# Head rows stacked by transfers instead of matmuls, and the order of a round changed, in a four-layer conditioned sequence kernel

**Profile.** How to read it: one execution, slowest core, us unless ns; L and a number is a source line. 1 busy time by engine, 2 the same in 40 slices (tenths; PEclk the granted TensorE clock), 3 DMA queues, 4 the chain that set the end, 5 groups by cost and what they waited for, 6 DMA issues and landing times.

```text
span 1943.7 us, 35013 instructions
## 1 busy us (share of the span) xinstructions
PE 1696.0 (87%) x14072; PEld 1444.6 (74%) x14072; DVE 1048.0 (54%) x2215; ACT 868.6 (45%) x1692; POOL 295.4 (15%) x673
## 2 busy tenths in 40 slices
PE   5988888888887888889898989999988799999998
PEld 4746666667666767677777778777777699999998
DVE  2256766667566765566556666655556542242222
ACT  1155455554455445444545653444554443343332
POOL 2032333334443343000000000000000000000000
PEclk9688999999999898899999988999999799999999
DMA  9200000000001100000000110000001430200001
GB/s 238 82 2 9 8 7 8 2 8 7 30 4 48 35 8 2 7 7 7 8 29 12 51 38 20 20 12 12 19 20 54 137 84 10 71 10 10 16 28 31
DMA packets 40877, 58.99 MB, mean 30 GB/s; under 512 B 5000, under 2 KB 34595, under 8 KB 40720
## 3 DMA queue, kind: packets, MB, share of 16 engines
q1 hardware_dynamic: 40720, 56.77, 10.6%
HBM read 48.88 MB, written 7.48 MB: 29 GB/s over the span
## 4 chain that ended last, share of the span: by engine, by line
PE 58%; DVE 20%; ACT 11%; issue 8%; POOL 1%; DMA 1%; POOLq 0%; SPq 0%; DVEq 0%; ACTq 0%
PE bank L443 19%; PE bank L771 13%; PE bank L745 4%; PE bank L647 4%; ACT pT L1376 4%; DVE mx L1753 3%; PE bank L462 3%; PE bank L682 3%; PE bank L716 2%; DVE g_lo L1802 2%; ACT g_hi L1390 2%; DVE inv L1759 2%; PE bank L430 2%; ACT gf L1390 2%; PE bank L701 2%
## 5 line engine op out<-in xcount | busy, mean ns | idle before, releaser
L1802 DVE TENSOR_TENSOR g_lo<-gf,g_hi 128x512 fp32r<-128x512 f32 (+1 forms) x240 | 155.5, 658 | 340.7 <-ACT gf L1390 340.6
L1390 ACT ACTIVATE g_hi<-bank 128x512 fp32r<-128x512 f32 (+1 forms) x240 | 133.7, 557 | 372.3 <-PE bank L443 371.0
L1753 DVE TENSOR_REDUCE mx<-bank 128x2 f32<-128x512 f32 x384 | 243.8, 680 | 36.0 <-PE bank L682 36.0
L1376 ACT ACTIVATE pT<-bank 128x512 f32<-128x512 f32 x384 | 197.5, 618 | 47.1 <-PE bank L701 46.5
L1141 POOL TENSOR_TENSOR rstd<-var_eps,mhalf 128x2 f32<-128x2 f32 x48 | 37.8, 788 | 933.2 <-DVE var_eps L1711 933.2
L771 PE MATMUL bank<-w_hi,g_hi 128*128 128x288 f32 x576 | 173.7, 302 | 0.0
L771 PE MATMUL bank<-w_lo,g_hi 128*128 128x288 f32 x576 | 173.7, 302 | 0.0
L771 PE MATMUL bank<-w_hi,g_lo 128*128 128x288 f32 x576 | 173.1, 301 | 0.0
L1359 ACT ACTIVATE stack_q<-bank 119x512 fp32r<-119x512 f32 x96 | 57.3, 597 | 257.5 <-PE bank L647 257.3
L682 PE MATMUL bank<-stack_k,stack_q 54*128 54x256 f32 x768 | 101.5, 334 | 55.1 <-ACT stack_q L1359 36.9
L443 PE MATMUL bank<-h_hi,w_hi 128*128 128x256 f32 x432 | 137.9, 319 | 0.0
(11 more groups left out here) (319 smaller groups left out, 4696.9 us busy)
## 6 DMA issues: line engine op xcount, KB each, us to landing
gates<-gate_rows SPq DMA_DIRECT2D x72, 144.0 KB, 3.3
w_raw<-in_L_cond_w SPq DMA_DIRECT2D x3, 1296.0 KB
w_raw<-in_L_cond_w SPq DMA_DIRECT2D x3, 1152.0 KB
x_raw<-in_L_cond_w SPq DMA_DIRECT2D x2, 1296.0 KB
x<-in_x SPq DMA_DIRECT2D x1, 2304.0 KB, 17.2
x_raw<-in_L_cond_w SPq DMA_DIRECT2D x2, 1152.0 KB
out_x<-x SPq DMA_DIRECT2D x8, 288.0 KB, 2.4
wrot<-in_L_cond_W SPq DMA_DIRECT2D x1, 2268.0 KB
```

The lines of the kernel that those rows point to most:

```text
L1376: nc.scalar.activation(pT[:, g % 2, h % HG, :], d.t[:, :], ACT.Exp, scale=SCALE).then_inc(d.drained, 1)
L1390: last = nc.scalar.activation(dst[:, 2 * k:2 * k + n, :].rearrange("p m s -> p (m s)"), d.t[:, 0:n * S], ACT.Gelu_apprx_tanh)
L1753: v.tensor_reduce(mx[:, hd, p, :], d.t[:, :].rearrange("p (j s) -> p j s", j=TT), AX.X, ALU.max, negate=True)\
L1802: v.tensor_tensor(lo, f, f32(hi), ALU.subtract).then_inc(g_ready, 1)
```

**Timings so far.**

| | before |
|---|---|
| median of 3 runs | 1948.45 us (1946.4 to 1952.27) |
| the profiled execution, time | 1945.5 us |
| its span | 1943.7 us |
| PE busy | 1696.0 us (87%), 14072 matmuls |
| VectorE (DVE) busy | 1048.0 us (54%) |
| ScalarE (ACT) busy | 868.6 us (45%) |
| GpSimd (POOL) busy | 295.4 us (15%) |
| mean granted TensorE clock | 0.947 of full speed |
| mean DMA traffic | 30 GB/s |

**Reference program.**

```python
def layer(x, c, ...):                       # layers 0, 1, and the attention of 3
    sh1, sc1, g1, sh2, sc2, g2 = split(silu(c) @ W_ada + b_ada, 6)
    h = layernorm(x) * (1 + sc1) + sh1
    q, k, v = split_heads(h @ W_qkv + b_qkv)
    o = softmax(q @ k.T * 18 ** -0.5) @ v
    x = x + g1 * (o @ W_proj + b_proj)
    h = layernorm(x) * (1 + sc2) + sh2
    return x + g2 * (gelu(h @ W_fc1 + b_fc1) @ W_fc2 + b_fc2)
# layer 2: U = qr(P).Q (288x64); R = expm(A(silu(c) @ W.T + b)) (64x64, skew A)
#   x = x + ((x @ U) @ R - x @ U) @ U.T
# layer 3: mlp replaced by
#   cw = softmax over the top 2 of h @ w_gate;  moe = sum_e cw[e] * mlp_e(h);  x = x + g2 * moe
```

**Modification.**

`put`, `stacked` and the placing matrix go. The columns of `W_qkv` are rearranged once for each layer by 14 transfers from DRAM to DRAM, so that group k of the projection yields head pairs k, k + 3 and k + 6. High and low parts of q and k go to a buffer `qk`, and 18 transfers a unit (`stack_heads`), issued by SyncE, copy rows from `qk` to `stack` in SBUF; the row of ones beside k is written once by GpSimd. All three groups of the projection are now done in the preceding round. `project` stands ahead of the second half of fc2; the first layer norm of unit r + 2 is done in round r; ScalarE and VectorE do their parts in the new order, Householder steps included, and the rotation lags by 13 rounds rather than 14. In MIX the fc1 of the next entry runs one step further ahead. The diff, cut to its core:

```diff
...
+ROT_LAG = 13
...
         area_at = top[0]
-        stack_q = sb("stack_q", [P, HP, S], F32R)
-        stack_k = sb("stack_k", [P, HP, S], F32R)
+        stack = sb("stack", [P, 2, HP, S], F32R)
...
-        qk_hi = sb("qk_hi", [QK_ROWS, 2, 2 * S], F32R)
-        qk_lo = sb("qk_lo", [QK_ROWS, 2, 2 * S], F32R)
+        qk = sb("qk", [QK_ROWS, 4, 3, S], F32R)
...
+        def arrange_qkv(eng, l):
+
+            for of, to in ((qkv_w[l], qkv_dram[l, 0:C, :]), (row(qkv_b[l]), qkv_dram[l, C:C + 1, :])):
+                of_pairs, to_pairs = [ap[:, 0:2 * C].rearrange("r (g x c) -> r g x c", g=2, c=2 * D) for ap in (of, to)]
+                for j in range(3):
+                    n = len(range(3 * j, min(3 * j + 3, HP)))
+                    for g in range(2):
+                        eng.dma_start(to_pairs[:, g, j::3, :], of_pairs[:, g, 3 * j:3 * j + n, :]).then_inc(qkv_out[l], 16)
+                eng.dma_start(to[:, 2 * C:3 * C], of[:, 2 * C:3 * C]).then_inc(qkv_out[l], 16)
+
         def units_of(r):
...
+
+        def qk_rows(k):
+
+            return 2 * D * len(range(k, HP, 3))
...
                 for g in range(2):
-                    a_ = (2 * k + g) * QK_ROWS
-                    b_ = a_ + QK_ROWS
-                    last = split_mm(d.t[0:b_ - a_, g * S:(g + 1) * S], weight(wqkv_hi, wqkv_lo, wqkv_c, a_, b_), h_of(0))
+                    a_ = C * g + k * QK_ROWS
+                    last = split_mm(d.t[0:rows, g * S:(g + 1) * S], weight(wqkv_hi, wqkv_lo, wqkv_c, a_, a_ + rows), h_of(0))
                 last.then_inc(d.filled, 1)
...
-                if p % 2 == 0:
-                    for k in (p // 2, 4 + p // 2):
-                        empty(pe, ring(u, f"pl{k}"))
+                if p % 3 == 0:
+                    pe.wait_ge(stack_in[p // 3], 16 * 6 * (u + 1))
...
@@ -843,35 +844,24 @@
                 mlp = m is not None
                 rot = rotated_in(r)
                 if t is not None:
-                    put(t, 0)
-                    put(t, 4)
                     scores(t, 0)
                     scores(t, 1)
                     beside(r, 0)
-                    put(t, 1)
-                    put(t, 5)
                     scores(t, 2)
-                    put(t, 2)
-                    by_feature(t, 2)
                     scores(t, 3)
-                    beside(r, 1)
                 if m is not None:
                     ln_transposes(m, 1)
                 if t is not None:
-                    put(t, 6)
-                    put(t, 3)
                     scores(t, 4)
-                    put(t, 7)
                     scores(t, 5)
                 if m is not None:
                     if m >= 2 * NB:
                         gate(m)
                     layer_fc1(m, 0)
-                if t is not None:
+                    layer_fc1(m, 1)
+                if t is not None:
+                    beside(r, 1)
                     scores(t, 6)
-                if mlp:
-                    layer_fc1(m, 1)
-                if t is not None:
                     scores(t, 7)
                 if mlp:
                     layer_fc1(m, 2)
...
+                if n is not None:
+                    ln_transposes(n, 0)
                 if t is not None:
                     scores_T(t, 0)
...
@@ -893,13 +885,12 @@
                     scores_T(t, 3)
                     beside(r, 3)
                     attend(t, 0)
-                if t is not None:
                     scores_T(t, 4)
                     scores_T(t, 5)
+                if n is not None:
+                    by_feature(n, 0)
+                if t is not None:
                     attend(t, 1)
-                if n is not None:
-                    ln_transposes(n, 0)
-                if t is not None:
                     scores_T(t, 6)
                     scores_T(t, 7)
                 if rot is not None:
...
                     attend(t, 2)
                     beside(r, 4)
                     attend(t, 3)
-                if n is not None:
-                    by_feature(n, 0)
-                if rot is not None:
-                    rotate(rot, "rot")
-                if t is not None:
                     row_sums(t)
                 if n is not None:
                     by_feature(n, 1)
-                    values(n)
+                if rot is not None:
+                    rotate(rot, "rot")
                 if t is not None:
                     beside(r, 5)
                     spread_sums(t)
+                if n is not None:
+                    by_feature(n, 2)
+                    values(n)
+                if t is not None:
+                    project(t)
                 if mlp and r < NU:
                     layer_fc2(m, 1)
-                if t is not None:
-                    project(t)
-
+
+            def mix_fc1(i, k):
+                e, b = MIX[i]
+                ws = sets[e % 2]
+                tok = slice(S * b, S * (b + 1))
+                if k == 0:
+                    if b == 0:
+                        pe.wait_ge(w_lo["w1"], 2 * (3 + e))
+                    pe.wait_ge(m_in[b], 48)
+                fc1(mix_key(i), k, (ws.w1_hi, ws.w1_lo, ws.w1_c),
+                    ([m_hi[:, q, tok] for q in range(2)], [m_lo[:, q, tok] for q in range(2)], m_c[:, tok]))
+
+            mix_fc1(1, 0)
             for i, (e, b) in enumerate(MIX):
                 ws = sets[e % 2]
-                after = MIX[i + 1] if i + 1 < len(MIX) else None
                 pe.wait_ge(w_lo["w2"], 2 * (3 + e))
                 ds = [fill(mix_key(i), f"fc2_{j}") for j in range(TT)]
                 for k in range(5):
@@ -936,16 +937,9 @@
...
-                            if b2 == 0:
-                                pe.wait_ge(w_lo["w1"], 2 * (3 + e2))
-                            pe.wait_ge(m_in[b2], 48)
-                        fc1(mix_key(i + 1), k, (nx.w1_hi, nx.w1_lo, nx.w1_c),
-                            ([m_hi[:, q, tok] for q in range(2)], [m_lo[:, q, tok] for q in range(2)], m_c[:, tok]))
+                    i2, k2 = (i + 1, k + 1) if k < 4 else (i + 2, 0)
+                    if i2 < len(MIX):
+                        mix_fc1(i2, k2)
         @block.sync
...
             def load_qkv(l):
-                load_with_bias("qkv", wqkv_raw, wqkv_c_raw, qkv_w[l], qkv_b[l])
+                sp.wait_ge(qkv_out[l], 16 * N_QKV_PARTS)
+                load_with_bias("qkv", wqkv_raw, wqkv_c_raw, qkv_dram[l, 0:C, :], qkv_dram[l, C, :])
+
+            def stack_heads(u):
+
+
+                for k in range(3):
+                    empty(sp, ring(u, f"qk{k}"))
+                for i in range(3):
+                    n = len(range(3 * i, min(3 * i + 3, HP)))
+                    for hd in range(2):
+                        first = D * (2 * i + hd)
+                        for part, kinds in enumerate((slice(0, 3, 2), slice(0, 4, 3), slice(1, 3, 1))):
+                            to = BROW * hd + D * part
+                            sp.dma_start(f32(stack[to:to + D, :, 3 * i:3 * i + n, :]),
+                                         f32(qk[first:first + D, kinds, 0:n, :])).then_inc(stack_in[i], 16)
             def load_wp(l):
...
                     skew_rows(32 * (r - 1) + 16, min(32 * r, RD - 1))
+                if r in (3, NB + 3):
+                    arrange_qkv(sp, r // NB + 1)
                 if m in (NB - 1, 2 * NB - 1):
                     full(sp, ring(m, "fc1_4"))
                     load_w1(layer_of(m) + 1, w1_raw, w1_c_raw)
+                if n is not None:
+                    stack_heads(n)
+                if m in (NB - 1, 2 * NB - 1):
...
             for i in range(MAX_SQ):
                 last = nc.gpsimd.memset(thr[:, i:i + 1], float(2 ** i))
             last.then_inc(side_clear, 1)
+            full(pool, ring(("ada", 0), "g1"))
+            nc.gpsimd.tensor_copy(stack[0:BROW + HR + 1, 1, :, :].rearrange("r p s -> r (p s)"),
+                                  k_row[0:BROW + HR + 1, 0:1].broadcast_to([BROW + HR + 1, HP * S])).then_inc(k_ones, 1)
...
             def qk_high(u, k):
+                if k == 0:
+                    for i in range(3):
+                        wait(act, stack_in[i], 16 * 6 * u)
                 d = ring(u, f"qk{k}")
                 full(act, d)
-                nc.scalar.activation(qk_hi[:, k % 2, :], d.t[0:QK_ROWS, :], ACT.Copy).then_inc(qk_hi_ready, 1)
-
-            def stacked(u, k):
-                d = ring(u, f"pl{k}")
-                full(act, d)
-                dst = (stack_q if k < 4 else stack_k)[0:BROW + HR + 1, 2 * (k % 4):2 * (k % 4) + 2, :].rearrange("r p s -> r (p s)")
-                src = d.t[0:BROW + HR + 1, :]
-                if k < 4:
-                    nc.scalar.activation(dst, src, ACT.Copy).then_inc(d.drained, 1)
-                else:
-                    nc.scalar.activation(dst, src, ACT.Identity, bias=k_row[0:BROW + HR + 1, 0:1], scale=1.0).then_inc(d.drained, 1)
+                rows = qk_rows(k)
```

(134 more changed lines are left out.)

25 lines of the change are left out of this document (10 added, 15 removed).

**Outcome.** The kernel now needs 4.1% more time.

| | before | after |
|---|---|---|
| median | 1950.4 us (4 runs) | 2030.8 us (4 runs, 2024.7 to 2034.2) |
| ratio | | 1.041, 95% interval 1.0388 to 1.0433 |
| the profiled execution's span | 1943.7 us | 2022.9 us |
| PE busy | 1696.0 us | 1665.0 us |
| mean granted TensorE clock | 0.947 | 0.882 |

The account below looks back on a forecast made before the run. The prediction took TensorE (PE) as setting the rounds and summed 1948 - 131 (matmuls, waits) + 36 (maxima) - 24 (projection) + 12 (transfers) + 12 (start) - 10 (MIX) = 1843 us, range 1790 to 1905.

Parts of the forecast that it names:

- The gain from the placing matmuls: Head of each round: removing 768 placing matmuls and the scores' waits for stacked copies saves at most 131 us together.
- 94 us of matmuls: In the rounds: 768 placing matmuls removed, four taking 0.49 us in the chain, so 94 us saved.
- 37 us of waits: Before the scores: PE's waits for the stacked copies go, 36.9 us saved.
- the very first: Rounds from 84 to 1480 us: PE, busy 1210.8 of 1396 us, sets the rounds, with 185 us of gaps.
- the allowance of 36 us: Head of the round: VectorE's eight pairs of maxima follow with little between, costing 1.5 us a round, 36 us.
- A further 24 us: Projection moved into the stretch where PE waits for the exponentials: about 1 us a round back, 24 us.
- The transfers, sized at 12 us: Stacking, 18 a unit: first third lands in time, the rest under the first scores; 12 us for rounds otherwise.
- The strongest counter-case: Small-partition transfers land late, 5 us in every round (120 us), start 25 us later: about 1964 us; slower 0.06.
- A start 12 us later: Kernel start: weight columns go through DRAM before loading, in pieces of 144 bytes; an estimate of 12 us later.
- MIX was to give 10 us: MIX, with fc1 a step further ahead: about 10 us saved.

**Why the prediction of a gain was wrong.**

The prediction was 1843 us, between 1790 and 1905; the kernel took 2030.8 us, 4.1% more than before.

**The main cause of the loss, which the sum had no term for.** The Householder steps, laid between the attention and MLP work of the first eleven rounds, hold up queues that run in order. With all but one step left out, the kernel before takes 1857.2 us and the kernel after 1857.0 us; with all 64 steps they take 1946.0 and 2030.8 us. The steps cost 89 us in the old order and 174 in the new. In each step PE spreads a row, ScalarE copies it, VectorE takes a dot product of the copy, GpSimd makes a factor, VectorE updates the rows, and PE takes the next. Over ten rounds VectorE waited 148.4 us in all for ScalarE's copy, up to 7.3 us at once, where it had been 58.4 us. Work that PE needed next stood behind that wait: `tmp`, which frees a bank of fc2, and `o_lo`, the normalised output for the projection. In the old order `tmp` stood right behind the dot product; in the new one the four operations that split the layer norm came between. With ScalarE's copy moved ahead of one projection copy, and `tmp` moved ahead of the dot product and the splitting, the kernel took 1972.2 us, VectorE's wait for the copy fell to 75.7 us, and PE's waits for `tmp` and `o_lo` in those rounds fell from 59.8 to 4.3 us. That shows the mechanism for about 58 of the 85 us, the two moves together; the other 27 were not traced to single places. The prediction did not mention the steps, and so put their new places at nothing without a reason. The Trainium skill, DVE: scalar operands, raw-bit mode, write accounting and state across instructions, section 5, says that "The DVE's queue is one in-order queue"; the 7.32 us of idle time before the dot product, with ready work behind it, agree.

The steps account for the loss, not for the missing gain. Without them the change, forecast to give 105 us, gives nothing: the rounds are 25 us longer in the new kernel, and MIX and the start give 21 of that back.

**The gain from the placing matmuls was sized from PE's busy time: wrong.** The prediction took PE as the bound, since it was busy in 1210.8 of 1396 us, and put 94 us of matmuls and 37 us of waits down as a gain, less 36 us that VectorE's maxima would take back. Left out altogether after the first unit in the old order, the stacking is worth 18 us (1927.7 against 1946.0). The matmuls' time lay largely under chains of other engines: without them PE waited 59.1 us for the Householder row instead of 26.6, 41.2 us for the normalised input `xn` instead of 13.9, and 25.1 us for `h_c`, the split layer norm, instead of 2.5. The step that failed is the very first, that TensorE sets the rounds; the allowance of 36 us had the right direction and was about 77 us too small. A further 24 us were to come from projection work moved to where PE waits for the exponentials; those waits were 10.9 us in all before and 2.0 after, so that term could not have been had.

**The transfers, sized at 12 us, cost 50.** With all later transfers left out the new order takes 1980.6 us against 2030.8. The issue took 0.78 us apiece (median) and not the 0.58 us of the small transfers of before, and in the round read the twelfth landed 12.8 us behind the last low part. The prediction had the right place, the groups behind the first, and believed that they would land under the first scores; eight matmuls of the scores take 0.74 us in the chain of before. Yet the 94.3 us of PE's wait for the transfers is not their price either: 50 us of it could be had back, the rest turned into waits for VectorE. Nor would the matmuls have been cheaper in the new order: put back there, they gave 2027.0 us. The strongest counter-case, 120 us by late transfers and a late start, had the right sign of the result, a part of its cause with too large a price, and not the main one. The Trainium skill, DMA: Bandwidth & Descriptors, Anatomy of one DMA, gives about 2.0 us of fixed cost for one transfer issued by GpSimd; here, issued by SyncE, the rows of maxima took 1.8 us to land (median), which is near it, and the price in this case came from 18 of them in a row.

**The start and MIX.** A start 12 us later was forecast; the first mark came 4.2 us earlier, at 102.6 us. MIX was to give 10 us; the stretch from the last mark to the end, MIX included, gave 19.7, and in it the 24 waits of fc2 for its bank, 21.5 us, are gone.

**The clock.** The sum left it at its old level. TensorE has two levels, 1.2 and 2.4 GHz. In the new order without the transfers, the stretch from 873.4 to 882.05 us, in which PE waited for VectorE, and the 5.15 us behind it read

```profile
873.40:882.05 8.65, 5.08 (x44) 3.40 (x44) 8.54 (x18) 3.19 (x5) 1.53 (x5) 0.80 0.09 20
882.05:887.20 5.15, 5.15 (x30) 5.01 (x31) 3.03 (x5) 1.09 (x3) 0.00 (x0) 0.67 0.01 3
```

The clock is the third number from the end. PE, busy in 5.08 of 8.65 us, is granted 0.80; in the next 5.15 us, busy throughout, 0.67. There 28 matmuls of fc1 take 5.11 us; 28 of the projection took 3.53 us some 20 us earlier, at a clock of 1.00. The kernel before has such places too (0.64 from 860 to 867 us), but its mean in the ten Householder rounds was 0.94, and the new kernel's 0.82. The price is not small. In these rounds PE did 323 matmuls fewer, about 40 us at 0.49 us for four, and was yet busy 14 us longer: an estimate of 53 us of the 94 lost. When the two moves took 62 us from these rounds, 27 of them were PE's busy time, for the same matmuls. So the lower clock came with the waits and made them dearer. No run changed it alone, and that both kernels took 1857 us without the steps, the new one at 0.899 and the old one at 0.953, doesn't show that it is free, as the new one then had fewer matmuls to do. The Trainium skill, TensorE: Matmul & The Clock Gate, What's actually happening, says that the throttled state is the default and activity releases it; the stretch agrees, as from 887.2 to 889.0 us, behind the 5.15 busy ones, the clock was 1.00 again.

**What to carry to other kernels.**

A busy share of 87% doesn't make an engine the bound: leave the work out in a copy of the kernel, or read which wait would take its place, before it is counted as a gain. Where a side chain crosses four engines with in-order queues, its place in each queue can matter more than its work: the same 63 steps cost 89 us in one order and 174 in another. After any change of order, look at the idle time before its instructions and at what stands ready behind them. Divide the two traces by a mark that recurs each round: the loss of 4.1% that looked like the transfers' lay in ten rounds of twenty-four.

**What was not expected of the hardware.**

Two issuing queues were far from twice as fast as one. 18 transfers of a unit (72 to 108 KB each, 1728 KB together) took 15.1 us to issue on SyncE alone, 0.84 us each; split between SyncE and ScalarE, nine on each took 11.0 us, 1.2 us each on either queue, with single issues up to 2.21 us, and a transfer was 6.4 us on its way instead of 3.3. These are figures of one round; over all rounds the median issue rose from 0.78 to 0.93 us, and the kernel from 2030.8 to 2046.1 us. In the changed kernel the transfers moved 132 to 135 GB/s in that stretch (from 880.3 to 888.0 us). Which part is shared, the making of the descriptors or the moving of the bytes over 18 partitions at a time, was not separated.
